# The last layer of a two-layer kernel with its PSUM banks divided anew

### What does this kernel compute?

```python
q, k, v = (proj(Wq, bq), proj(Wk, bk), proj(Wv, bv))
q = q * cos + rotate_half(q) * sin
k = k * cos + rotate_half(k) * sin
attn = jnp.einsum('bhqd,bhkd->bhqk', q, k) * scale
attn = jax.nn.softmax(attn, axis=-1)
out = jnp.einsum('bhqk,bhkd->bhqd', attn, v)
...
g, m = jax.lax.top_k(probs, k)
xin = jax.vmap(lambda xb, mb: xb[mb])(x, m)
h = jax.nn.gelu(jnp.einsum('nekd,edf->nekf', xin, w1))
h = jnp.einsum('nekf,efd->nekd', h, w2)
weighted = g[..., None] * h
out = jnp.zeros((n * t, d), dtype=jnp.float32).at[flat_idx].add(weighted.reshape(-1, d))
...
x = x + s * g
```

### Which lines change?

The eight banks are divided anew: two pairs (0-1 and 2-3) for maxima and small work, bank 4 for the sums, and banks 5, 6 and 7 as three single banks for all that had used the two pairs. A maximum reduces 1024 columns over two banks in one instruction. Exps, gelus and the copies of projections take 512 columns each. The matmuls up of an expert stand behind the sums of the step instead of between its two pairs of scores, with four feeds in between instead of two, and the gelus behind both pairs of exps. The four gates stand at steps 250, 257, 264 and 271, where they were at 246, 258, 270 and 279, with the loads ahead of them placed to suit.

```diff
+GATES_AT = (250, 257, 264, 271)
...
             if slot in (1, 6) and 0 <= r < STEPS:
                 clock += BLOCK
-            if slot in (3, 5) and piece == UP:
-                clock += 2 * FOUR
             if slot == 7 and 0 <= r - 1 < STEPS:
                 clock += VALUES
-            if slot in (8, 9, 10, 11) and (piece == DOWN or list_at(s) >= 0):
+            if slot in (8, 9, 10, 11) and (piece in (UP, DOWN) or list_at(s) >= 0):
...
-            def pair_bank():
-
-                return 4 + 2 * (next(job) % 2)
+            def one_bank():
+
+                return ps[:, 5 + next(job) % 3, :]
...
             def exps(r, pair):
 
-                bank = pair_bank()
-                act.wait_ge(S("sT_ps"), 2 * r + pair + 1)
                 if pair == 0 and r >= 2:
                     act.wait_ge(S("pv_done"), r - 1)
-                A(big[r % 2][:, 2 * pair:2 * pair + 2].rearrange("p j c -> p (j c)"), banks(bank, 2), ACT.Exp,
-                  scale=HD ** -0.5).then_inc(S("exp_done"), 1)
+                for j in range(2):
+                    n = 4 * r + 2 * pair + j
+                    act.wait_ge(S("sT_ps"), n + 1)
+                    A(big[r % 2][:, 2 * pair + j], one_bank(), ACT.Exp, scale=HD ** -0.5).then_inc(S("exp_done"), 1)
...
-                A(o_T[h % 2][:], ps[:, 3, :], ACT.Copy).then_inc(S("o_ready"), 1)
+                A(o_T[h % 2][:], ps[:, 4, :], ACT.Copy).then_inc(S("o_ready"), 1)
...
+            def gelu(u, q):
+
+                act.wait_ge(S("hid_ps"), 4 * u + q + 1)
+                if u and q == 0:
                     act.wait_ge(S("y_ps"), u)
-                A(hid[:, 2 * q2:2 * q2 + 2].rearrange("p q c -> p (q c)"), banks(bank, 2),
-                  ACT.Gelu_apprx_tanh).then_inc(S("hid_ready"), 1)
+                A(hid[:, q], one_bank(), ACT.Gelu_apprx_tanh).then_inc(S("hid_ready"), 1)
...
-                if piece == UP:
-                    gelu(u, 0)
-                    gelu(u, 1)
                 if 0 <= r < STEPS:
                     exps(r, 1)
+                if piece == UP:
+                    for q in range(4):
+                        gelu(u, q)
...
-                if s in (246, 258, 270):
-                    gates((s - 246) // 12)
-                if s == END + 1:
-                    gates(B - 1)
+                if s in GATES_AT:
+                    gates(GATES_AT.index(s))
...
             def maxima(s, c):
 
                 G, k = s // 16, s % 8
-                for j in range(2):
-                    n = 4 * s + 2 * c + j
-                    h = (G % 4) * HG + 2 * (s % 16 // 8) + j
-                    b_ = bank()
-                    dve.wait_ge(S("s_ps"), n + 1)
-                    V.tensor_reduce(top2[:, c, h * NBLK + k:h * NBLK + k + 1], b_, AX_X, ALU.max).then_inc(S("top_done"), 1)
+                n = 2 * s + c
+                h = (G % 4) * HG + 2 * (s % 16 // 8)
+                b_ = bank()
+                dve.wait_ge(S("s_ps"), n + 1)
+                V.tensor_reduce(top2[:, c, h * NBLK + k:h * NBLK + k + NBLK + 1:NBLK], ps[:, b_:b_ + 2, :], AX_X,
+                                ALU.max).then_inc(S("top_done"), 1)
...
-            used1, used2 = [None] * 3, [None] * 2
+            used1, used2 = [None] * 2, [None] * 3
             job1, job2 = counter(), counter()
 
             def bank(release, value):
 
-                i = next(job1) % 3
+                i = next(job1) % 2
                 if used1[i]:
                     pe.wait_ge(S(used1[i][0]), used1[i][1])
                 used1[i] = (release, value)
-                return ps[:, i, :]
-
-            def pair_bank(release, value):
-
-                i = next(job2) % 2
+                return 2 * i
+
+            def one_bank(release, value):
+
+                return ps[:, bank(release, value), :]
+
+            def third_bank(release, value):
+
+                i = next(job2) % 3
                 if used2[i]:
                     pe.wait_ge(S(used2[i][0]), used2[i][1])
                 used2[i] = (release, value)
-                return 4 + 2 * i
+                return 5 + i
...
+                bk = bank("top_done", 2 * s + c + 1)
                 for j in range(2):
-                    n = 4 * s + 2 * c + j
                     r = slice(64 * j, 64 * j + ROWS)
-                    M(bank("top_done", n + 1), q_op[r, o, k * P:(k + 1) * P], k_op[r, o, cols[c]],
-                      start=True, stop=True).then_inc(S("s_ps"), 1)
+                    m = M(ps[:, bk + j, :], q_op[r, o, k * P:(k + 1) * P], k_op[r, o, cols[c]], start=True, stop=True)
+                m.then_inc(S("s_ps"), 1)
...
             def scores(r, pair):
 
                 G, c, k = r // 16, r % 16 // 8, r % 8
                 o = 2 * (G % 4) + pair
-                bk = pair_bank("exp_done", 2 * r + pair + 1)
+                bks = [third_bank("exp_done", 4 * r + 2 * pair + j + 1) for j in range(2)]
                 for j in range(2):
                     rr = slice(64 * j, 64 * j + ROWS + 3)
-                    m = M(ps[:, bk + j, :], k_op[rr, o, k * P:(k + 1) * P], q_op[rr, o, cols[c]], start=True, stop=True)
-                m.then_inc(S("sT_ps"), 1)
+                    M(ps[:, bks[j], :], k_op[rr, o, k * P:(k + 1) * P], q_op[rr, o, cols[c]],
+                      start=True, stop=True).then_inc(S("sT_ps"), 1)
...
+                bk = third_bank("hid_ready", 4 * u + q + 1)
                 if q == 0:
                     pe.wait_ge(S(f"expert_loaded{e % 2}"), 32 * (e // 2) + 32)
                     pe.wait_ge(S("x_in_ready"), u + 1)
-                m = M(ps[:, up_bank[0] + q % 2, :], w1[e % 2][:, q * P:(q + 1) * P], x_in[:], start=True, stop=True)
-                if q % 2:
-                    m.then_inc(S("hid_ps"), 1)
+                M(ps[:, bk, :], w1[e % 2][:, q * P:(q + 1) * P], x_in[:], start=True, stop=True).then_inc(S("hid_ps"), 1)
...
                 feed(s, 1)
-                if piece == UP:
-                    for q2 in range(2):
-                        up(u, 2 * q2)
-                        up(u, 2 * q2 + 1)
-                        feed(s, 3 + 2 * q2)
                 if 0 <= r < STEPS:
                     scores(r, 1)
                 feed(s, 6)
                 if 0 <= r - 1 < STEPS:
                     sum_values(r - 1)
                 feed(s, 7)
+                if piece == UP:
+                    for q in range(4):
+                        up(u, q)
+                        feed(s, 8 + q)
...
-                if G >= GROUPS - 3:
-                    load_acc(G - GROUPS + 3)
-            load_acc(B - 1)
+                if G == GROUPS - 2:
+                    load_acc(0)
+            for b in range(1, B):
+                load_acc(b)
```

More of the change, by code:

```diff
@@ L117, with first_job, bank_after_scores @@
 FEED = feed_table()
-def first_pair(s):
-    n = 5
+def first_job(s):
+    n = 10
     for q in range(s):
         piece, b = unit_at(q)[1], q // 64 + 1
-        n += 2 * (0 <= q - LAG < STEPS) + 2 * (piece == UP) + (piece == DOWN) + (list_at(q) >= 0) + (piece == TURN)
-        n += b < B and q % 64 in FRONT_AT
-        n += q - LAG >= 67 and (q - LAG - 67) % 64 == 0
-    return n
-def pair_after_scores(s):
-    return 4 + 2 * ((first_pair(s) + 2 * (s >= LAG)) % 2)
+        n += 4 * (0 <= q - LAG < STEPS) + 4 * (piece == UP) + (piece == DOWN) + (list_at(q) >= 0) + (piece == TURN)
+        n += 2 * (b < B and q % 64 in FRONT_AT)
+        n += 2 * (q - LAG >= 67 and (q - LAG - 67) % 64 == 0)
+    return n
+def bank_after_scores(s):
+    return 5 + (first_job(s) + 4 * (s >= LAG)) % 3
 def mixed_layers(nc, t, out):
@@ L392, in load_ops @@
                 if G >= 4:
-                    sp.wait_ge(S("sT_ps"), 32 * (G - 3))
+                    sp.wait_ge(S("sT_ps"), 64 * (G - 3))
                 for i, op in ((0, q_op), (1, k_op)):
@@ L479, in front @@
                 n = next(steps)
-                pool.wait_ge(S("qk_ready"), 4 * b + 2 * i + 2)
+                pool.wait_ge(S("qk_ready"), 8 * b + 4 * i + 4)
                 gp.tensor_tensor(rot[0][:], rot[0][:], cos[:], ALU.mult)
@@ L505, in values @@
             def values(b):
-                pool.wait_ge(S("v_copied"), b + 1)
+                pool.wait_ge(S("v_copied"), 2 * b + 2)
                 gp.tensor_tensor(v_tok[b % 2][:], v_tok[b % 2][:], over(b_v[:], 1, NBLK), ALU.add).then_inc(S("v_ready"), 1)
@@ L580, in _ @@
                         values(b)
-                if s in (248, 260, 272):
-                    finish((s - 248) // 12)
+                if s - 2 in GATES_AT[0:3]:
+                    finish(GATES_AT.index(s - 2))
         @block.scalar
@@ L709, in keep_qk @@
                 dst = rot_k[w % 2] if b == 0 and w >= 2 else rot[w % 2][:]
-                A(dst, banks(bank, 2), ACT.Identity, bias=b_qk[:, w:w + 1]).then_inc(S("qk_ready"), 1)
+                for c in range(2):
+                    act.wait_ge(S("qk_ps"), 8 * b + 2 * w + c + 1)
```

(123 more changed lines are left out.)

9 lines of the change are left out of this document (3 added, 6 removed).

### What did one profiled run look like?

One profiled execution on the slowest core, in us unless ns is written; L12 is line 12 of the kernel. 1 busy time (PEld: TensorE's weight loads), 2 busy tenths in 40 slices (PEclk: granted clock), 3 DMA queues, 4 the chain that ended last, 5 costly groups with the idle time before them and its releaser, 6 DMA issues.

```text
span 1881.8 us, 21680 instructions
## 1 busy us (share of the span) xinstructions
PE 1503.8 (80%) x7320; PEld 554.8 (29%) x7320; DVE 1426.0 (76%) x2293; ACT 975.7 (52%) x986; POOL 632.5 (34%) x363
## 2 busy tenths in 40 slices
PE   4876896688769767646798898889998989897776
PEld 3322332233224222321222222323332322332211
DVE  4499679957994898579888876686887787886531
ACT  1453346335434642310276675656666667666577
POOL 0166217613760564030052033622235423222020
PEclk8899999998999899765699998999999999999788
DMA  5044014402430342130021111311121212111012
GB/s 159 1 179 156 22 47 166 145 0 91 156 111 0 124 156 100 48 101 1 19 80 44 23 26 25 93 28 40 30 42 45 74 30 44 29 26 33 21 19 56
DMA packets 65581, 121.96 MB, mean 65 GB/s; under 512 B 9550, under 2 KB 35030, under 8 KB 65366
## 3 DMA queue, kind: packets, MB, share of 16 engines
q1 hardware_dynamic: 52956, 108.29, 18.0%
q0 software_dynamic: 12544, 12.59, 4.1%
HBM read 99.23 MB, written 23.72 MB: 65 GB/s over the span
## 4 chain that ended last, share of the span: by engine, by line
PE 43%; DVE 27%; issue 15%; ACT 13%; DMA 1%; SPq 1%; DVEq 0%; POOL 0%; ACTq 0%; POOLq 0%
DVE top L1156 10%; PE ps L1612 9%; ACT big L725 6%; PE ps L1590 6%; PE ps L1600 4%; PE ps L1661 3%; PE ps L1671 3%; DVE hc L879 3%; PE ps L1331 3%; DVE hs L879 3%; DVE hc L887 3%; PE ps L1321 2%; ACT ps L604 2%; PE ps L1489 2%; PE ps L1357 2%
## 5 line engine op out<-in xcount | busy, mean ns | idle before, releaser
L1156 DVE TENSOR_REDUCE top<-ps 128x1 f32<-128x512 f32 x1024 | 646.7, 683 | 197.5 <-PE ps L1590 194.5
L725 ACT ACTIVATE big<-ps 128x1024 f32<-128x1024 f32 x512 | 494.1, 1026 | 331.9 <-PE ps L1600 330.2
L1590 PE MATMUL ps<-k_op,q_op 48*128 48x512 bf16 x1024 | 278.8, 416 | 84.7 <-DVE top L1156 70.5
L1612 PE MATMUL ps<-big,v_grp 128*32 128x512 f32 x2048 | 289.1, 638 | 10.3 <-ACT o_T L733 9.8
L1321 PE MATMUL ps<-hc,ident 128*128 128x512 f32 x512 | 246.7, 606 | 0.0
L1600 PE MATMUL ps<-q_op,k_op 51*128 51x512 bf16 x1024 | 204.8, 400 | 43.4 <-ACT big L725 30.5
L543 POOL DMA_INDIRECT acc_dram<-y_out,row x64 | 100.5, 1571 | 395.1 <-DVE y_out L1202 356.0
L604 ACT ACTIVATE ps<-dt_,a_neg 128x1024 f32<-128x1024 f32 x128 | 142.1, 1116 | 142.5 <-DVE hc L879 78.3
L460 POOL TENSOR_TENSOR hs<-xc,dA 128x1024 f32<-128x1024 f32 x64 | 153.9, 2407 | 115.0 <-DVE hc L887 63.8
L1590 PEld LDWEIGHTS ps<-k_op,q_op 48*128 48x128 bf16 x1024 | 65.8, 94 | 401.7 <-DVE top L1156 321.2
L1314 PE MATMUL ps<-bc,pick 96*128 96x512 bf16 x256 | 79.8, 394 | 118.3 <-DVE hc L887 118.3
(11 more groups left out here) (231 smaller groups left out, 1826.5 us busy)
## 6 DMA issues: line engine op xcount, KB each, us to landing
dA<-b_dram SPq DMA_DIRECT2D x128, 512.0 KB, 3.7
q_op<-ops_dram SPq DMA_DIRECT2D x32, 192.0 KB, 3.7
k_op<-ops_dram SPq DMA_DIRECT2D x32, 192.0 KB, 4.8
ops_dram<-qk_parts SPq DMA_DIRECT2D x7, 768.0 KB, 3.6
w<-in_w POOLq DMA_DIRECT2D x16, 256.0 KB, 3.7
ops_dram<-qk_parts SPq DMA_DIRECT2D x7, 512.0 KB, 4.5
x_all<-in_x SPq DMA_DIRECT2D x4, 512.0 KB, 6.2
places<-acc_dram SPq DMA_DIRECT2D x4, 512.0 KB, 4.3
```

Source lines behind the costliest of these rows:

```text
L725: A(big[r % 2][:, 2 * pair:2 * pair + 2].rearrange("p j c -> p (j c)"), banks(bank, 2), ACT.Exp, scale=HD ** -0.5).then_inc(S("exp_done"), 1)
L1156: V.tensor_reduce(top2[:, c, h * NBLK + k:h * NBLK + k + 1], b_, AX_X, ALU.max).then_inc(S("top_done"), 1)
L1590: M(bank("top_done", n + 1), q_op[r, o, k * P:(k + 1) * P], k_op[r, o, cols[c]], start=True, stop=True).then_inc(S("s_ps"), 1)
L1612: m = M(ps[32 * j:32 * j + 32, 3, :], v_grp[G % 2][:, k, j, :], big[r % 2][:, j, :], start=(k == 0), stop=(k == NBLK - 1), skip_group_chec ...
```

### What were the times without the change?

| what | value |
|---|---|
| time, median of 3 runs | 1882.49 us (1882.19 to 1883.95) |
| the profiled execution, its own time | 1884.07 us |
| its span | 1881.8 us |
| mean granted TensorE clock | 0.916 of full speed |
| TensorE busy over the span | 1503.8 us (80%) |
| VectorE busy over the span | 1426.0 us (76%) |
| ScalarE busy over the span | 975.7 us (52%) |
| TensorE / VectorE / ScalarE busy, 1300 to 1400 us | 91.11 / 81.90 / 70.45 us |
| granted clock in that stretch | 0.97 |

### Faster or slower?

The kernel now needs 10.6% more time.

The changed kernel took 2084.13 us (median of 4 runs, 2077.83 to 2088.61) against 1883.22 us for the kernel before in the same comparison. The ratio is 1.106, with a 95% interval of 1.103 to 1.109: slower by about 201 us. The profiled execution took 2088.11 us; its span is 2085.9 us, where that of before is 1881.8 us.

The account below looks back on a forecast made before the run. No engine alone was taken to set the pace: TensorE's one queue stops wherever VectorE or ScalarE hasn't freed a bank. 90 us lost against 63 won, 8 more lost, 4 given back: about +30 us, so 1910 us, range 1850 to 1960.

Parts of the forecast that it names:

- The mechanism: Scores on three single banks: the second pair needs the bank of the step's own first exp, so TensorE idles.
- the idle time before the second pair: TensorE, between a step's two score pairs: about 0.7 us idle in each step.
- The step that failed: Score waits partly overlap existing VectorE waits, leaving 0.35 us net per step: 256 x 0.35 = 90 us lost.
- a gain of 63 us: TensorE's waits for VectorE at the max-scores mostly go: 21 passes x 3 = 63 us won.
- the last steps: Steps at the end, without max-scores: perhaps 8 us more lost.
- the gate: Last gate moved out of the end: gives back about 4 us.
- The gain of the wide maxima: Maxima taken as whole pairs with a second pair free: most VectorE waits go, 63 us won.
- The reduce: VectorE, one reduce of 1024 columns: an estimated 1.2 us against 1.37 us for two of 512.
- The narrow exps: ScalarE: two exps of 512 columns cost about 2 x 603 = 1206 ns against 1026 ns for one of 1024.
- The rival way out: VectorE slack removes nearly all stops, other feeds fill the score gap: near 1850 us; faster by over 0.2% had 0.29.

### Why was the prediction wrong?

The direction was right: slower was given 0.65. The time was not: 1910 us with a range of 1850 to 1960 us, against 2084.13 us.

**The main cause of the outcome.** The kernel got slower because the ring of PSUM banks into which TensorE writes the scores, and from which ScalarE takes the exps, has three single banks instead of two pairs. TensorE issues scores in pairs of two banks, in program order. With three banks the second pair of a step finds one bank free and must wait until ScalarE has read the first score of the same step; in the trace the two pairs start 1.22 us apart with 0.84 us of standing still. With everything else equal (the changed kernel's order of work, exps of 512 columns, maxima of 512 columns) the kernel took 1888.0 us on four single banks and 2131.4 us on three. That one bank is worth 243 us, more than the whole loss of 201 us.

**The mechanism was forecast, and its size per step nearly.** The prediction put the idle time before the second pair at about 0.7 us per step. The trace shows waits of 0.84 us in a step without expert work, and 237.1 us in all that ended with an exp, 237.1 / 256 = 0.93 us per step. In the kernel before it was 30.5 us, so 0.81 us per step is new.

**The step that failed: the loss was netted to 0.35 us per step, 90 us in all.** The prediction said that part of the new wait would lie over waits for VectorE that existed already, and halved it. It then subtracted the removal of those same waits a second time, as a gain of 63 us. The trace shows no such overlap to speak of: TensorE's idle time before the second scores rose by 239.4 - 43.4 = 196 us, while that before the scores for the maxima fell by 52.5 us only (84.7 to 32.2 us). The new wait stands between the two score pairs, the old ones stood at the maxima, elsewhere in the queue. All of it had to be counted, in all 256 steps. With the whole 0.7 us the same sum gives 179 - 63 + 8 - 4 = 120 us, an estimate of about 2003 us. The other 81 us or so come from the wait's size, the clock and the last steps.

**What the sum lacked: the clock.** Nothing in it priced slower matmuls. The busy time of TensorE rose by 41 us for the same work, although issuing the scores for the maxima as whole pairs had cut 59.5 us off their own (278.8 to 219.3 us); all other matmuls took about 100 us more. The mean granted clock went from 0.916 to 0.874. One place where it falls can be read in the trace of the changed kernel, at a stop of 2.15 us in the step behind one with gelus:

```profile
1318.77 0.38 PE L1608 MATMUL ps<-q_op,k_op 51*128 51x512 bf16 x2
1321.30 0.39 PE L1608 MATMUL ps<-q_op,k_op 51*128 51x512 bf16 x2 [2.15 <-ACT big L727]
1321.62 1.73 PE L1620 MATMUL ps<-big,v_grp 128*32 128x512 f32 x8
```

The sums right behind the stop take 1.73 us; in the next step they are at 1.07 us again. The stop is so long because ScalarE, behind those gelus, first loads the table for the exps, and TensorE waits that out too:

```profile
1319.26 1.28 ACT L727 ACT_TABLE_LOAD   x1
```

The Trainium skill, page "TensorE: Matmul & The Clock Gate", section "A second HAM failure mode: psum-queue depth-cycling", says that small idle times between groups of matmuls, which come from cycling through PSUM banks, let the clock swing between half and full. This trace agrees in that both levels occur, with a mean clock of 0.78 to 0.98 in the stretches of 100 us between 1000 and 2000 us, where the kernel before had 0.93 to 1.00 between 1000 and 1700 us. Not every short stop does it: from 1326.61 to 1329.37 us, with stops of 0.62 and 0.84 us, the sums of both steps take 1.06 to 1.07 us. What sets off a fall is not shown. That the clock goes with the bank is: from three banks to four, with the rest equal, the busy time fell from 1628.7 to 1500.1 us.

**The last steps were put at 8 us more, less 4 us for the gate; they cost 39 us.** The stage after the last maximum went from 76.0 to 115.3 us. At the full clock a step with its maxima took 2.76 us; here, without maxima, the clock fell to 0.53:

```profile
2024.45 0.61 PE L1608 MATMUL ps<-q_op,k_op 51*128 51x512 bf16 x2 [0.83 <-ACT big L727]
2024.99 1.94 PE L1620 MATMUL ps<-big,v_grp 128*32 128x512 f32 x8
2026.86 0.61 PE L1608 MATMUL ps<-q_op,k_op 51*128 51x512 bf16 x2
2028.30 0.61 PE L1608 MATMUL ps<-q_op,k_op 51*128 51x512 bf16 x2 [0.83 <-ACT big L727]
```

A step takes 3.85 us (2024.45 to 2028.30). Before, ScalarE paced these steps with twelve wide exps in a row, two to a step:

```profile
1835.12 11.26 ACT L725 ACTIVATE big<-ps 128x1024 f32<-128x1024 f32 x12 [0.56 <-PE ps L1600]
```

That is 11.26 / 6 = 1.88 us per step, with stops of TensorE that were shorter and not in every step:

```profile
1840.27 0.39 PE L1600 MATMUL ps<-q_op,k_op 51*128 51x512 bf16 x2
1840.86 0.39 PE L1600 MATMUL ps<-q_op,k_op 51*128 51x512 bf16 x2 [0.20 <-ACT big L725]
1841.18 1.07 PE L1612 MATMUL ps<-big,v_grp 128*32 128x512 f32 x8
1842.18 0.91 PE L1600 MATMUL ps<-q_op,k_op 51*128 51x512 bf16 x4
```

**The gain of the wide maxima was forecast about right.** The reduce was put at 1.2 us and takes 1.223 us. The gain of 63 us measured 47 us, as the difference between narrow and wide maxima, both on three exp banks (2131.4 against 2084.1 us, single runs 27 to 66 us apart). What they would bring beside four exp banks is not shown. VectorE's total wait for TensorE nevertheless rose from 194.5 to 380.8 us, so its speed wasn't what was missing any more.

**The narrow exps cost less than their durations say.** The prediction set 2 x 603 ns against 1026 ns. In an unbroken row they take 0.504 us each. With the same order of work in both, the kernel with narrow exps on four single banks was 13 us slower than with wide ones on two pairs (1888.0 against 1875.2 us).

**The new orders gained.** The prediction gave 4 us to the last gate moved out of the end. The kernel before with all the reordering and nothing else (matmuls up and gelus behind the scores, gates and loads moved) gained 9 us (1875.2 against 1884.5 us).

Divided over the runs the change reads 1884.5 - 9 (orders) + 13 (narrow exps) + 243 (one bank less) - 47 (wide maxima) = 2084.5 us. It comes out at the measured 2084.13 us because each term is the difference of two neighbouring runs; another order of the parts could give other terms. The rival way out, in which other feeds fill the gap and the kernel ends near 1850 us, did not come: the queue has next to nothing at that place. When the previous step's sums were put there, with the same exps and gelus, the time fell by 119 us to 1965.6 us, which shows that the gap, more than the work of ScalarE, is what costs. It did not come back whole, since a second gap opened where the sums had been.

What stays open is how the 243 us would split with a clock that doesn't move. Between the profiles with three and with four banks 126 us are waits and 129 us are slower matmuls, but slower matmuls also shift the waits.

### What carries over to other kernels?

Count a ring of buffers in the units that its producer takes at once. Three banks taken two at a time let only one pair be in flight and tie each pair to the release of the first half of the one before; four let two pairs be in flight. Before moving a bank from one ring to another, write down for each issue which release it needs and what the producer has to do until then; if it has nothing, the whole latency of matmul, read and handover is lost at each turn. A gain on one wait and a loss on another are added, not set off, unless both stand at the same place in the queue.

### What did the runs show of the hardware?

The same short stop came with either level of the clock. In steps of 2.76 us with a stop of 0.84 us the sums took 1.06 to 1.07 us, and from 1960 to 1970 us the granted clock was 0.99. In the steps behind the last maximum, 3.85 us long with a stop of 0.83 us, the sums took 1.94 us, and the clock was 0.50 from 1980 to 2070 us. That stretch began behind a stop of 1.64 us, and one of 4.05 us lies in it. The kernel before has stops of 4.26 and 3.50 us in its last 76 us, with sums at the lower level behind each, but there they were back at 1.06 us within 10 us, and the other stops around them are mostly of 0.20 to 0.50 us. So a short but regular wait can go with a loss greater than itself; what decides the level is not shown.

Exps of 512 columns from PSUM take 0.60 us alone and 0.504 us each in a row of eight, so in an unbroken row the price of cutting an exp in two is 0.07 us and not the 0.18 us that the single durations give. In the changed kernel, where they come in twos and fours, ScalarE's busy time for the exps rose from 494.1 to 555.7 us, 0.12 us for each of the 512 that were cut.
